# C's rows by broadcast DMA and B times delta u by TensorE transposes, in the scan loop of a one-core Mamba, attention and mixture kernel

**Trace summary.** The page is one execution under the profiler, slowest core; times in us unless marked ns, Lnnn a source line. Parts: engine busy times, 40 slices in busy tenths (PEclk is TensorE's granted clock), DMA queues, the critical chain, the costliest instruction groups (busy, mean ns, idle before and its releaser), DMA issues.

```text
span 221.9 us, 2408 instructions
## 1 busy us (share of the span) xinstructions
PE 204.2 (92%) x725; PEld 83.3 (38%) x727; DVE 168.9 (76%) x277; ACT 138.6 (62%) x200; POOL 96.1 (43%) x117
## 2 busy tenths in 40 slices
PE   7998999979999799969898878998999999999993
PEld 2443443324443344324322224575433333333331
DVE  4603699999999999999999996576736863853853
ACT  3637888986889877897776650455682623633531
POOL 7904648678686787868878672000000000000000
PEclk9999999969999699999999999999999999999998
DMA  4799960000000000000000000000000000000000
GB/s 123 195 212 164 199 100 3 1 0 1 0 0 0 0 3 0 0 0 0 0 1 0 0 1 3 0 0 0 4 0 0 1 0 3 0 0 0 0 0 24
DMA packets 8674, 5.76 MB, mean 26 GB/s; under 512 B 7189, under 2 KB 7894, under 8 KB 8662
## 3 DMA queue, kind: packets, MB, share of 16 engines
q1 hardware_dynamic: 8566, 5.59, 12.2%
q10 hardware_dynamic: 96, 0.03, 0.1%
HBM read 5.49 MB, written 0.13 MB: 25 GB/s over the span
## 4 chain that ended last, share of the span: by engine, by line
PE 49%; POOL 24%; issue 11%; ACT 10%; DVE 3%; POOLq 1%; DVEq 0%; ACTq 0%
POOL rings L350 23%; PE ps L999 18%; PE ps L1014 10%; PE ps L794 4%; PE ps L761 3%; ACT rings L436 3%; PE ps L825 3%; ACT rings L428 2%; PE ps L897 2%; ACT L446 2%; ACT L448 1%; POOL du L339 1%; ACT delta L409 1%; PE ps L788 1%; PE ps L1021 1%
## 5 line engine op out<-in xcount | busy, mean ns | idle before, releaser
L350 POOL TENSOR_TENSOR rings<-rings 128x512 f32<-128x512 f32 x63 | 79.3, 1269 | 28.0 <-DVE rings L575 26.7
L825 PE MATMUL ps<-rings,ident 128*128 128x512 f32 x128 | 70.1, 631 | 6.2 <-POOL rings L350 6.2
L575 DVE TENSOR_TENSOR_SCAN rings<-rings,ps 128x512 f32<-128x512 f32 x64 | 75.8, 1205 | 0.0
L732 DVE TENSOR_TENSOR rings<-ps,si 128x512 f32<-128x512 f32 (+1 forms) x44 | 30.4, 691 | 25.3 <-ACT si L497 24.2
L497 ACT ACTIVATE si<-ps 128x512 f32<-128x512 f32 (+1 forms) x44 | 26.3, 597 | 32.7 <-PE ps L999 31.9
L428 ACT ACTIVATE rings<-delta,a_neg 128x510 f32<-128x510 f32 x64 | 43.7, 712 | 4.1 <-DVE rings L575 4.0
L568 DVE TENSOR_TENSOR ps<-ps,du 128x512 f32<-128x512 f32 x64 | 42.1, 680 | 2.7 <-PE ps L839 2.2
L436 ACT ACTIVATE rings<-ps 128x1024 f32<-128x1024 f32 x32 | 32.6, 1020 | 15.3 <-POOL rings L350 10.1
L999 PE MATMUL ps<-fd,wup 64*128 64x512 f32 (+1 forms) x176 | 41.4, 607 | 0.6 <-DVE fd L667 0.5
L825 PEld LDWEIGHTS ps<-rings,ident 128*128 128x128 f32 x128 | 23.3, 197 | 30.0 <-POOL rings L350 21.4
L999 PEld LDWEIGHTS ps<-fd,wup 64*128 64x128 f32 (+1 forms) x176 | 15.9, 182 | 24.5 <-issue 14.1
(11 more groups left out here) (172 smaller groups left out, 145.2 us busy)
## 6 DMA issues: line engine op xcount, KB each, us to landing
wup<-w_up_dram SPq DMA_DIRECT2D x8, 341.0 KB, 5.1
wdn<-w_down_dram SPq DMA_DIRECT2D x4, 160.0 KB
w_conv<-conv_w_dram SPq DMA_DIRECT2D x1, 576.0 KB, 4.1
wdn<-w_down_dram SPq DMA_DIRECT2D x4, 128.0 KB
xg<-x_grp_dram SPq DMA_DIRECT2D x1, 128.0 KB, 2.6
xc<-x_chan_dram SPq DMA_DIRECT2D x1, 128.0 KB, 2.9
xt<-x_tok_dram SPq DMA_DIRECT2D x1, 128.0 KB, 2.6
out_dram<-res SPq DMA_DIRECT2D x2, 64.0 KB, 1.6
```

Source lines behind the costliest of these rows:

```text
L350: nc.gpsimd.tensor_tensor(hc[:, q], hs[:, q], cs[:, q], ALU.mult).then_inc(weighted, 1)
L575: nc.vector.tensor_tensor_scan(hs[:, q, :], da[:, q].rearrange("p b l -> p (b l)"), driven(q), 0.0, ALU.mult, ALU.add).then_inc(scanned, 1)
L732: nc.vector.tensor_tensor(gated[0:rows, S % GATED, :], ps[0:rows, BANK_H + 2 * (S % 3) + 1, :], si[0:rows, S % 2, :], ALU.mult).then_inc(g ...
L825: nc.tensor.matmul(ps[:, BANK_Y, :], ident[:], hc[:, q % BODY, :], start=False, stop=last_state).then_inc(y_ready if last_state else summe ...
```

**Timings so far.**

| what | value |
|---|---|
| time, median of 3 runs | 224.23 us (223.97 to 224.27) |
| the profiled execution | 223.63 us, its span 221.9 us |
| TensorE matmul busy | 204.2 us (92%), 725 instructions |
| VectorE busy | 168.9 us (76%), 277 |
| ScalarE busy | 138.6 us (62%), 200 |
| GpSimd busy | 96.1 us (43%), 117 |

**Reference program.**

```python
# B, H, W, D_MODEL = 2, 16, 16, 64; D_INNER = 128; D_STATE = 16; K = 4 directions; l = 256
xc    = silu(conv3x3(x @ in_proj) + conv_b)
xs    = stack([xc by rows, reversed, xc by columns, reversed])
dts, Bst, Cst = split(xproj(xc))                       # per direction; B and C: 16 rows of l tokens
delta = softplus(dts @ dt_w + dt_b)
A     = -exp(A_logs)
def step(h, inp):                                      # over l, for each direction, channel and state
    dt, bt, ct, ut = inp
    h = exp(dt[..., None] * A) * h + (dt * ut)[..., None] * bt[:, None, :]
    return h, einsum('bdn,bn->bd', h, ct)
y = sum over directions(scan(step) + D * u)            # then gate, out_proj, residual
t = t + window_attention(layer_norm(t))
t = t + top2_of_8_experts(layer_norm(t))
```

**Change tried.**

- For directions 1 to 3 the six-part projection is also kept in fp32 (`cb`); its 16 rows of C go to an array in HBM, and each is read back by a DMA that broadcasts it to 128 partitions, into a ring of six slots (`cr`). GpSimd reads that slot in place of `cs`. Direction 0 keeps the old way.
- For 16 of the 64 states (`SCALED`), all in directions 1 to 3, B times delta u is made in another way. `du` is transposed to tokens once per direction and copied to `du_tok`; B by token (`b_tok`) is a product with u; ScalarE scales four 128x128 tiles by a per-partition scalar, and TensorE transposes these into the bank that VectorE scans. VectorE's product and TensorE's spread of B are left out in these states.
- The softplus of the next direction, the flips, the projections and their waits move to other states; `skip(0)` and the first flip move from ahead of the loop into it; state 3 of direction 0 is spread ahead of the loop; two of the dummy warm-up products at the start and two more behind are left out; `w_xp` is loaded before `xc`.

```diff
-DELTA_AT = [11, N + 11, 2 * N + 10]
-TIMES_AT = [13, N + 13, 2 * N + 12]
+DELTA_AT = [11, N + 2, 2 * N + 2]
+TIMES_AT = [13, N + 4, 2 * N + 4]
+BT_AT = 12
+DUT_AT = [N + 4, N + 14, 2 * N + 10]
+SCALED = [N + 8, N + 10, N + 12, N + 14, 2 * N + 6, 2 * N + 8, 2 * N + 10, 2 * N + 12, 2 * N + 14,
+          3 * N + 1, 3 * N + 3, 3 * N + 5, 3 * N + 7, 3 * N + 9, 3 * N + 11, 3 * N + 13]
+SCALE_LEAD = 2
...
# SyncE
+            for k in range(1, K):
+                sp.wait_ge(rows_kept, k)
+                sp.dma_start(c_rows[k], cb[N:2 * N]).then_inc(rows_out, 16)
+                sp.wait_ge(rows_out, 16 * k)
+                for n in range(k * N, (k + 1) * N):
+                    if n >= N + ROWS:
+                        sp.wait_ge(weighted, n - ROWS + 1)
+                    sp.dma_start(cr[:, row_slot(n)], c_rows[k, n % N:n % N + 1].broadcast_to([P, T])).then_inc(row_in[row_slot(n)], 16)
...
# GpSimd
-                    if q % 2 == 0:
-                        wait(pool, c_kept, k * N // 2 + BODY // 2 * i + q // 2 + 1)
+                    if k:
+                        pool.wait_ge(row_in[row_slot(n)], row_loads(n))
+                    elif q % 2 == 0:
+                        pool.wait_ge(c_kept, BODY // 2 * i + q // 2 + 1)
-                    nc.gpsimd.tensor_tensor(hc[:, q], hs[:, q], cs[:, q], ALU.mult).then_inc(weighted, 1)
+                    nc.gpsimd.tensor_tensor(hc[:, q], hs[:, q], cr[:, row_slot(n)] if k else cs[:, q], ALU.mult).then_inc(weighted, 1)
...
# ScalarE
+                    wait(act, rows_out, 16 * (k - 1))
+                    nc.scalar.activation(cb[:], ps[0:2 * N, BANK_XP, :], ACT.Copy).then_inc(rows_kept, 1)
...
+            def scale_state(n):
+                j, k = SCALED.index(n), n // N
+                act.wait_ge(bt_kept, 1)
+                act.wait_ge(dut_kept, k)
+                if j >= 2:
+                    act.wait_ge(b_ready, SCALED[j - 2] + 1)
+                for t in range(NT):
+                    last = nc.scalar.activation(scaled[:, j % 2, t, :], du_tok[:, k % 2, t, :], ACT.Copy,
+                                                scale=b_tok[:, t, k // 2, k % 2 * N + n % N:k % 2 * N + n % N + 1])
+                last.then_inc(scaled_ready, 1)
...
-                    if q % 2:
+                    if q % 2 and k == 0:
                         ...
                         nc.scalar.activation(cs[:, two], ps[:, BANK_C:BANK_C + 2, :], ACT.Copy).then_inc(c_kept, 1)
+                    if n + SCALE_LEAD in SCALED:
+                        scale_state(n + SCALE_LEAD)
...
# VectorE
                 def times_b(q):
                     n = k * N + BODY * i + q
+                    if n in SCALED:
+                        return
...
# TensorE
+            def turn_scaled(n):
+                j = SCALED.index(n)
+                pe.wait_ge(scaled_ready, j + 1)
+                for t in range(NT):
+                    last = nc.tensor.transpose(driven(n % BODY)[:, t * P:(t + 1) * P], scaled[:, j % 2, t, :], ident[:])
+                last.then_inc(b_ready, 1)
...
+                        if n in SCALED:
+                            turn_scaled(n)
+                        else:
+                            spread_b(k, n)
-                    if q % 2 == 0 and n:
+                    if q % 2 == 0 and 0 < n < N:
                         wait(pe, c_kept, k * N // 2 + BODY // 2 * i + q // 2)
                         ...
-            pe.wait_ge(left_ready, 1)
-            flip_channels(0)
+            pe.wait_ge(part_kept, 3)
+            pe.wait_ge(delta_ready, 1)
+            spread_b(0, DIRECT)
             pe.wait_ge(diag_ready, K // 2)
-            skip(0)
             states_loop(body)
```

More of the change, by code:

```diff
@@ L32 @@
 TAPS = 9
-WARM_UP = 8
+WARM_UP = 6
 GATED = 4 * BODY
 QK_AT = 3 * N
-DELTA_AT = [11, N + 11, 2 * N + 10]
-TIMES_AT = [13, N + 13, 2 * N + 12]
+DELTA_AT = [11, N + 2, 2 * N + 2]
[5 more added lines that the diff above has]
+SCALE_LEAD = 2
 DIRECT = 3
+ROWS = 6
 REACH = 3
@@ L108, in hybrid_kernel @@
         gated = rings[:].rearrange("p r (q t) -> p (r q) t", q=BODY)
+        b_tok = sb("b_tok", [P, NT, 2, 2 * N])
+        du_tok = sb("du_tok", [P, 2, NT, D])
+        scaled = sb("scaled", [P, 2, NT, D])
+        cb = sb("cb", [2 * N, T])
+        cr = sb("cr", [D, ROWS, T])
+        c_rows = nc.dram_tensor("c_rows", (K, N, T), FP32, kind="Internal").ap()
         yg = sb("yg", [D, T])
@@ L180, in hybrid_kernel @@
                              "weighted", "summed"))
+        bt_ready, bt_kept, dut_ready, dut_kept, scaled_ready = (
+            sem(n) for n in ("bt_ready", "bt_kept", "dut_ready", "dut_kept", "scaled_ready"))
+        rows_kept, rows_out = sem("rows_kept"), sem("rows_out")
+        row_in = [sem(f"row_in{i}") for i in range(ROWS)]
         y_ready, yg_ready, op_ready = (sem(n) for n in ("y_ready", "yg_ready", "op_ready"))
@@ L201, in tile_rows, with row_slot, row_loads @@
             return min(P, 2 * HID - ORDER[s] * P)
+        def row_slot(n):
+            return (n - N) % ROWS
+        def row_loads(n):
+            return 16 * ((n - N) // ROWS + 1)
         def groups_through(S):
@@ L238, in _ @@
             sp.dma_start(xg[:], x_grp).then_inc(x_in, 16)
+            sp.dma_start(w_xp[:], xproj).then_inc(xp_in, 16)
             sp.dma_start(xc[:], x_chan).then_inc(xc_in, 16)
-            sp.dma_start(w_xp[:], xproj).then_inc(xp_in, 16)
             sp.dma_start(w_in[:], in_proj).then_inc(win_in, 16)
@@ L436, in body @@
                         nc.scalar.activation(cs[:, two], ps[:, BANK_C:BANK_C + 2, :], ACT.Copy).then_inc(c_kept, 1)
-                    if n in (2, N + 3):
-                        keep_flipped(2 * k + 1)
+                    if n + SCALE_LEAD in SCALED:
+                        scale_state(n + SCALE_LEAD)
+                    if n == 3:
+                        keep_flipped(1)
+                    elif n == N + 7:
+                        keep_flipped(3)
                     elif n in (5, 7, 9):
                         keep_part(1, (n - 5) // 2)
[L441 to L444, removed]
+                    elif n in (N + 9, N + 11, N + 13):
+                        keep_part(2, (n - N - 9) // 2)
+                    elif n in (2 * N + 5, 2 * N + 7, 2 * N + 9):
+                        keep_part(3, (n - 2 * N - 5) // 2)
+                    elif n == BT_AT + 2:
+                        act.wait_ge(bt_ready, 2)
+                        nc.scalar.activation(b_tok[:].rearrange("p t h n -> p (t h n)"), ps[:, BANK_XP, 0:NT * 4 * N],
+                                             ACT.Copy).then_inc(bt_kept, 1)
+                    elif n - 1 in DUT_AT:
+                        j = DUT_AT.index(n - 1)
+                        act.wait_ge(dut_ready, j + 1)
+                        nc.scalar.activation(du_tok[:, (j + 1) % 2].rearrange("p t d -> p (t d)"), ps[:, BANK_XP, :],
+                                             ACT.Copy).then_inc(dut_kept, 1)
                     if n in DELTA_AT:
@@ L572, in scan @@
                     dve.wait_ge(da_ready, n + 1)
-                    dve.wait_ge(b_used, n + 1)
+                    if n in SCALED:
+                        dve.wait_ge(b_ready, n + 1)
+                    else:
+                        dve.wait_ge(b_used, n + 1 - sum(m < n for m in SCALED))
                     wait(dve, weighted, n - BODY + 1)
@@ L594, in _ @@
             dve.wait_ge(scanned, K * N)
-            dve.wait_ge(c_kept, K * N // 2)
+            dve.wait_ge(row_in[row_slot(K * N - 1)], row_loads(K * N - 1))
             dve.wait_ge(summed, K * N - BODY)
-            nc.vector.tensor_tensor(hc[:, BODY - 1], hs[:, BODY - 1], cs[:, BODY - 1], ALU.mult).then_inc(last_weighted, 1)
+            nc.vector.tensor_tensor(hc[:, BODY - 1], hs[:, BODY - 1], cr[:, row_slot(K * N - 1)], ALU.mult).then_inc(last_weighted, 1)
             dve.wait_ge(y_ready, 1)
@@ L775, in _ @@
             last.then_inc(mrc_ready, 1)
-            keep_warm(2, 5)
+            keep_warm(1, 5)
             pe.wait_ge(dt_in, 32)
@@ L782, in _ @@
                                  stop=True).then_inc(comb_ready, 1)
-            keep_warm(1, 5)
             pe.wait_ge(xn_ready, B)
@@ L826, in sum_state, with b_by_token, turn_du, spread_b @@
                                  stop=last_state).then_inc(y_ready if last_state else summed, 1)
+            def turn_scaled(n):
[4 more added lines that the diff above has]
+                last.then_inc(b_ready, 1)
+            def b_by_token(half):
+                pe.wait_ge(delta_ready, 2)
+                for t in range(NT):
+                    at = (2 * t + half) * 2 * N
+                    last = nc.tensor.matmul(ps[:, BANK_XP, at:at + 2 * N], u[:, 2 * half, t * P:(t + 1) * P],
+                                            w_xp[:, half, 2 * R:2 * R + 2 * N], start=True, stop=True)
+                last.then_inc(bt_ready, 1)
+            def turn_du(j):
+                pe.wait_ge(du_ready, j + 2)
+                for t in range(NT):
```

(57 more changed lines are left out.)

**Effect.**

| kernel | median | lowest to highest |
|---|---|---|
| before | 224.10 us | 222.24 to 224.27 (4 runs) |
| changed | 215.94 us | 212.25 to 218.01 (4 runs) |

The last experiment but one bears on the split: it lies in the start of the kernel. The profiled execution took 212.25 us, its span 210.5 us, 11.4 us less than before.

What follows compares the result with a forecast made beforehand. VectorE was taken to bound the scan loop; -9.4 us for 16 products, +1.0 for lost overlap and -0.5 for state 3 and the start sum to -8.9, or 215.3 us, range 212.0 to 221.5.

Steps and rivals of the forecast that it cites:

- Sixteen products at 0.585 us, less 1 us for lost overlap: Scan loop, VectorE: dropping the product in 16 states saves 9.4 us, less 1 us because GpSimd comes close.
- ScalarE "costs what it did": Scan loop, ScalarE: 24 copies of 1.02 us go, four scalings take about 1 us, so a pair's cost stays unchanged.
- TensorE's four transposes at 0.66 us: Scaled states, TensorE: a spread of B is traded for four transposes, 0.66 us.
- The earlier state 3 and the shorter start, 0.5 us together: Start and direction 0: spreading state 3 earlier and a shorter start give back some 0.5 us.
- The strongest way to slower: Loads of C's rows: at half of 195 to 212 GB/s, 48 rows take about 125 us, time near 265 us; held unlikely.

Runs made afterwards that it cites:

- The last experiment but one: The changed kernel with the four left-out dummy products of the start put back, nothing else: 212.72 to 213.67 us in 5 runs, median 213.29.

**Why the prediction was right, and where its steps were not.**

**The main cause.** Where its start ran at full pace the kernel became 10 us faster, because VectorE, which bounds the scan loop, has 16 products fewer. The loop, from its first product to the last product with C, shrank from 112.64 to 102.05 us; with the scaled states alone taken out of the changed kernel it was 110.49 us. That it could shrink at all needs the other half of the change: with the scaled states kept and C spread and copied the old way, ScalarE was busy for 16.00 of 16 us and the loop took 110.33 us. Neither half gives more than 0.84 us alone; together they give 9.12. Taken in this order, the 11.4 us between the profiled executions are 0.80 for the start, 1.47 for the moved side work in the loop, 0.68 for C's rows by DMA and 8.44 for the scaled states on top.

**Sixteen products at 0.585 us, less 1 us for lost overlap: the sum was right, the reason for the lost 1 us was not.** The scaled states took 8.44 us off the loop, against the 9.4 - 1.0 = 8.4 us of the sum. A pair of one scaled and one plain state takes 2.83 us in the trace where 2.85 was worked out. The microsecond was set aside because GpSimd comes close to VectorE, but in the loop no wait of VectorE names GpSimd. What is lost is one wait of 0.23 us for TensorE and four gaps in the last direction, together 0.95 us. In each of the four, a scan stands directly behind its own product, because the next state is a scaled one and has no product to put in between. Such a scan begins 0.76 to 0.77 us after the start of its product, once the product is done, in place of 0.585:

```profile
99.02 0.67 DVE L630 TENSOR_TENSOR ps<-ps,du 128x512 f32<-128x512 f32 x1
99.78 1.22 DVE L640 TENSOR_TENSOR_SCAN rings<-rings,ps 128x512 f32<-128x512 f32 x1
```

That the size came out is therefore partly luck.

**ScalarE "costs what it did": nearly right in size, but its meaning was missed.** Four scalings were estimated at about 1 us and took 1.26. The prediction set the 24 dropped copies of 1.02 us against them and left ScalarE off the path; it did not say what would come if the copies stayed. They are the condition of the gain: 2 x 0.61 us of exponentials, 1.26 of scalings and 1.02 of copies add up to 3.50 us a pair, more than VectorE's 2.85, and with the copies kept the pair took 3.40 us. The Trainium skill, "ScalarE: Activation LUTs", section "What ACT_TABLE_LOAD costs", gives 186 ns plus 0.833 ns an element, 93 ns more for a per-partition operand, and 93 ns of overlap between two. By that a scaling of 128 elements lasts 386 ns; the trace agrees, 386 ns.

**TensorE's four transposes at 0.66 us: right**, 0.60 us in the changed kernel, and VectorE waited for TensorE only 0.2 us in those directions.

**The earlier state 3 and the shorter start, 0.5 us together: the failed step.** The first was worth more, and the second cost time. With neither scaled states nor rows by DMA the loop was 1.47 us shorter than before, and VectorE's wait of 1.41 us ahead of state 3 was gone; in the kernel before it is

```profile
27.99 0.70 DVE L568 TENSOR_TENSOR ps<-ps,du 128x512 f32<-128x512 f32 x1 [1.41 <-PE ps L839]
```

Two shorter waits, of 0.23 and 0.55 us, were gone with it and one of 0.41 us had come; as no run changed the spread of state 3 alone, its own share is not shown. The shorter start gave 0.80 us in the profiled execution, but in half of the eight runs it cost instead: TensorE's products came at about half the pace for a while (the products of `w_in` took 3.78 us in place of 1.98), and the loop began at 26.68 us where the kernel before has 21.80. With the four dummy products of the start put back all five runs, on another chip, came to 212.7 to 213.7 us. So the forecast of 215.3 us is near the measured 215.94 us partly by luck: with a steady start the change gives 213.3 us, and without the four dummy products half of the runs came to 4 to 5 us more than that. That TensorE's clock was at its lower level in those runs is argued from the pace of its products: the granted clock reads 1.00 there in this kernel, and 0.50 at such a start in the kernel with scaled states and C the old way. The Trainium skill, "TensorE: Matmul & The Clock Gate", section "What's actually happening", says that the number of matmuls run at the lower clock at the start differs from run to run; the pace of the products agrees, 1.98 us for those of `w_in` in one execution of this kernel and 3.78 in another.

**The strongest way to slower, DMA at half of 195 to 212 GB/s, 265 us: did not come, and its bound was wrong.** That rate was read from the start of the kernel before, where 7189 of 8674 packets were under 512 B and the DMA engines were full. With the rows of C, in packets of 2 KB, they moved 171 to 186 GB/s while 0.53 to 0.57 busy. That the size of the packets makes the difference is not shown, as no run changed it alone. With each row loaded twice they reached 387 GB/s in 8 us of the loop, and the kernel took 219.6 us. The Trainium skill, "DMA: Bandwidth & Descriptors", section "Specifications", gives about 358 GB/s as the HBM limit of one core, which is a stack's 716 GB/s divided by two cores. Here one core ran alone, and its loads, which broadcast one row to 128 partitions, were above that half: 387 GB/s for 8 us.

**What to carry to other kernels.**

When the bounding engine's work is moved to another, sum the receiver's whole period before and after: here ScalarE could take the scalings only because a DMA had taken the copies of C, and neither move alone was worth a microsecond. Read a rate limit off a stretch with loads of the same kind, and take the DMA's busy share beside its GB/s. When states lose their product, choose them so that no scan stands directly behind its own product; four such places cost 0.7 us here, and another choice of states was not tried. A dummy product that looks like waste at the start may hold TensorE's clock: repeat the run several times before it is cut, since a single fast profile shows only its 0.8 us of gain.

**What the runs showed of the hardware.**

- Without four dummy products of 128x512 in bf16 at the start, half of eight runs came to 217.5 to 218.0 us in place of 212.2 to 214.0, and between two traces the loop began 5.7 us later; with them none of five runs did. In the four traces with slow products at the start TensorE had idled for 0.36 to 0.67 us ahead of the group statistics' products; in the fast execution, and with the dummy products put back, it had not. In the kernel with scaled states and C the old way, where it was 0.67 us, the granted clock stood at 0.50, the 1.2 GHz level, from 8 to 14 us.
- A scan of VectorE began 0.76 to 0.77 us after the start of its product where that product stood directly ahead of it, and 0.585 us after the start of the product ahead of it where that was another state's.
- A DMA that broadcasts one 2 KB row from HBM to 128 partitions landed 3.3 us after its issue (median of 48); with two such loads a state it was 5.4 and 5.7 us.
- GpSimd's product took 1.27 us with its second operand in a tile that DMA fills at 153 to 201 GB/s, as it did before; VectorE's scan stayed at 1.20 us.
